# Graph network with a recurrent cell: another order of tile preparation and of the last units

### What is the reference?

```python
h = relu(layernorm(x))                      # (64, 128, 128)
A = (adj != 0)
for l in range(5):
    m   = h @ weight[l]
    agg = einsum('bij,bid->bjd', A, m)
    i_r, i_z, i_n = split(agg @ w_ih.T + b_ih, 3)
    h_r, h_z, h_n = split(h @ w_hh.T + b_hh, 3)
    r, z = sigmoid(i_r + h_r), sigmoid(i_z + h_z)
    n = tanh(i_n + r * h_n)
    h = (1 - z) * n + z * h
out = x + h * mask[..., None]
```

### What was edited?

Tiles 4 to 7 are prepared every 4 units instead of every 3, tiles 8 to 15 every 5 as before, in 9 stages instead of 10; the moments of tiles 4 to 7 are taken two units before stage 0. The copy that splits a tile into 16-bit halves becomes two copies in two units. Loads of adjacency and input move to stages 3 and 4, the transposes to stage 5, and results of earlier tiles are stored one unit later. The masks of tiles 12 and 13 are multiplied by GpSimd as those of earlier tiles are; tiles 14 and 15 are put together from two parts, x + mask z h on GpSimd and mask (z - 1) n on VectorE; and the last unit's tanh, product, subtraction and store work on halves of 256 columns. In the last unit the reset gate's products come first.

```diff
-FINISH = 3
-STAGES = 10
+FINISH = 4
+STAGES = 9
...
-    END = at[starts[-1], LAST]
+    END = N - 2
...
-        gap = 3 if t < starts[1] + GROUPS[1] else SPREAD
+        gap = 4 if t < starts[2] else SPREAD
         prep[t] = min(at[t, 0] - STAGES, prep[t + 1] - gap if t + 1 < TILES else N)
...
+    measured = {prep[t] - (2 if t < starts[2] else 0): t for t in prep}
...
-    storing = {adds[t] + 1: t for t in ends}
-    fetching = {ends[t] - FETCH: [t] for t in ends}
-    fetching.setdefault(N - FINISH - FETCH, []).append(TILES - 1)
+    storing = {adds[t] + 1 + (t < starts[-1]): t for t in ends if t < TILES - 2}
+    fetching = {ends[t] - FETCH: [t] for t in ends if t < TILES - 2}
+    for K, t in enumerate((TILES - 2, TILES - 1), N - FINISH - 1):
+        fetching.setdefault(K - FETCH, []).append(t)
...
# SyncE
-                if K in tile_at_stage[0]:
-                    load_adj(tile_at_stage[0][K])
-                    if tile_at_stage[0][K] + FIRST < TILES:
-                        load_x(tile_at_stage[0][K] + FIRST)
-                if K in tile_at_stage[6]:
-                    transpose_first(tile_at_stage[6][K])
-                    transpose_halves(tile_at_stage[6][K])
+                if K in tile_at_stage[5]:
+                    transpose_first(tile_at_stage[5][K])
+                    transpose_halves(tile_at_stage[5][K])
+                if K in tile_at_stage[3]:
+                    load_adj(tile_at_stage[3][K])
+                if K in tile_at_stage[4] and tile_at_stage[4][K] + FIRST < TILES:
+                    load_x(tile_at_stage[4][K] + FIRST)
...
+            sp.wait_ge(last_out, 1)
+            sp.dma_start(out_t[TILES - 2], x_out[:, (TILES - 2) % FRING]).then_inc(stored[(TILES - 2) % FRING], 16)
+            sp.wait_ge(last_out, 2)
+            sp.dma_start(half_of(out_t[TILES - 1], 0), half_of(x_out[:, (TILES - 1) % FRING], 0)).then_inc(
+                stored[(TILES - 1) % FRING], 16)
...
# TensorE, last_products
+                s_product(K, 0, ps_r).then_inc(r_mm, 1)
                 s_product(K, 1, ps_z).then_inc(z_mm, 1)
-                s_product(K, 0, ps_r).then_inc(r_mm, 1)
...
# ScalarE
+            def last_gate_n(K, half):
+                act.wait_ge(npre_done, K + 1)
+                nc.scalar.activation(last_n[half][:, 0:TILE // 2], half_of(ps_in[K % 2], half), ACT.Tanh, bias=b_ih[:, 2:3],
+                                     scale=unscale[:, 0:1]).then_inc(n_done, 1)
...
+                if K in tile_at_stage[2]:
+                    layernorm(tile_at_stage[2][K], 0)
                 if K in tile_at_stage[3]:
-                    layernorm(tile_at_stage[3][K], 0)
+                    layernorm(tile_at_stage[3][K], 1)
                 if K in tile_at_stage[4]:
-                    layernorm(tile_at_stage[4][K], 1)
+                    natural_high(tile_at_stage[4][K])
+                if K in tile_at_stage[4]:
+                    split(tile_at_stage[4][K], 0)
                 if K in tile_at_stage[5]:
-                    natural_high(tile_at_stage[5][K])
-                if K in tile_at_stage[6]:
-                    split(tile_at_stage[6][K])
+                    split(tile_at_stage[5][K], 1)
...
# VectorE
-                if K in tile_at_stage[0]:
-                    moments(tile_at_stage[0][K])
+                if K in measured:
+                    moments(measured[K])
...
                 for half in range(2):
-                    if K in tile_at_stage[8 + half]:
-                        join(tile_at_stage[8 + half][K], half)
+                    if K in tile_at_stage[7 + half]:
+                        join(tile_at_stage[7 + half][K], half)
...
-                if 0 < K < N - 1:
+                if 0 < K < END:
                     new_state(K)
+                elif K == END:
+                    masked_open(K)
+                    open_n(K)
+                    result(K)
                 elif K:
                     masked_open(K)
-                    last_result(K)
-                if END <= K < N - 1:
-                    masked_state(K)
+                    last_open_n(K, 0)
+                    last_open_n(K, 1)
+                    last_result(K, 0)
+                    last_result(K, 1)
...
# GpSimd
+                if END > K - 1 >= at[starts[-1], LAST]:
+                    masked_result(units[K - 1][0])
                 kept(K)
-                if K == N - 1:
+                if K >= END:
                     kept_result(K)
-                    final(TILES - 2)
...
-                if K == N - FINISH:
-                    masked_last_h()
+                if K in (N - FINISH - 1, N - FINISH):
+                    masked_last_h(K - N + FINISH + TILES - 1)
```

More of the change, by code:

```diff
@@ L149, in gnn_kernel @@
         ps_s, ps_t, ps_f = bank("ps_s"), bank("ps_t"), bank("ps_f")
+        last_n = (ps_f, ps_s)
+        last_mask = (ps_f, ps_t)
         x_loaded = [sem(f"x_loaded{i}") for i in range(XRING)]
@@ L178, in gnn_kernel @@
         zh_done, masked, out_done = sem("zh_done"), sem("masked"), sem("out_done")
-        last_masked, last_h_masked, last_kept, open_done, last_out, last_hn_mm, mask_moved = sem("last_masked"), sem("last_h_masked"), sem("last_kept"), sem("open_done"), sem("last_out"), sem("last_hn_mm"), sem("mask_moved")
+        last_h_masked, last_kept, open_done, last_out, last_hn_mm, mask_moved = sem("last_h_masked"), sem("last_kept"), sem("open_done"), sem("last_out"), sem("last_hn_mm"), sem("mask_moved")
         h_hi_done, h_lo_done = sem("h_hi_done"), sem("h_lo_done")
@@ L183, in block_of, with half_of @@
             return tile_ap[:, q * P:(q + 1) * P]
+        def half_of(tile_ap, half):
+            return tile_ap[:, half * TILE // 2:(half + 1) * TILE // 2]
         def h_hi(t):
@@ L232, in transpose_halves @@
             def transpose_halves(t):
-                sp.wait_ge(split_done, t - FIRST + 1)
+                sp.wait_ge(split_done, 2 * (t - FIRST + 1))
                 if t - FIRST >= 2:
@@ L286, in _ @@
                     load_ends(t)
+            sp.wait_ge(last_out, 1)
[3 more added lines that the diff above has]
+                stored[(TILES - 1) % FRING], 16)
             for f in range(FRING):
-                sp.wait_ge(stored[f], 16 * len(range(f, TILES, FRING)))
+                sp.wait_ge(stored[f], 16 * (len(range(f, TILES, FRING)) + (f == (TILES - 1) % FRING)))
         @block.tensor
@@ L323, in h_products @@
                     pe.wait_ge(h_lo_done, inner[at[t, l - 1]])
-                if K == N - 1:
-                    pe.wait_ge(z_done, K)
-                    h_product(K, 1, ps_z)
                 if K:
@@ L329, in h_products @@
                 h_product(K, 0, ps_r)
[L330 to L334, removed]
+                if K:
+                    pe.wait_ge(z_done, K)
+                h_product(K, 1, ps_z)
+                if K == N - 1:
                     last_products(K)
@@ L460, in transposed, with split @@
                 nc.scalar.activation(h[:, t % RING], ps_t[:], ACT.Relu).then_inc(h_init, 1)
-            def split(t):
-                act.wait_ge(h0_done, 2 * t + 2)
+            def split(t, half):
+                act.wait_ge(h0_done, 2 * t + 1 + half)
                 if t - FIRST >= 2:
                     act.wait_ge(halves_loaded[t % 2], 16 * ((t - FIRST) // 2))
-                nc.scalar.copy(halves[:, t % 2], h0[:, t % LN].bitcast(U16).rearrange("p (c b) -> p b c", b=2)).then_inc(
-                    split_done, 1)
+                nc.scalar.copy(halves[:, t % 2, :, half * TILE // 2:(half + 1) * TILE // 2],
+                               h0[:, t % LN, half * TILE // 2:(half + 1) * TILE // 2].bitcast(U16).rearrange(
+                                   "p (c b) -> p b c", b=2)).then_inc(split_done, 1)
             def s_high(K):
@@ L498, in v_high, with move_mask @@
                 nc.scalar.activation(v_hi[:, l], folded(l)[:, 0:CG], ACT.Copy, scale=scale[:, 0:1]).then_inc(v_hi_done, 1)
[L500 to L505, removed]
+            def move_mask(t):
+                f = t % FRING
+                act.wait_ge(ends_loaded[f], 32 * (t // FRING + 1))
+                act.wait_ge(v_lo_done, L)
+                nc.scalar.copy(last_mask[t % 2][:], mask_in[:, f]).then_inc(mask_moved, 1)
             def store_last():
                 t = TILES - 1
-                act.wait_ge(last_out, 1)
-                act.dma_start(out_t[t], x_out[:, t % FRING]).then_inc(stored[t % FRING], 16)
+                act.wait_ge(last_out, 3)
+                act.dma_start(half_of(out_t[t], 1), half_of(x_out[:, t % FRING], 1)).then_inc(stored[t % FRING], 16)
             def squares(weights, begin, sums):
@@ L550, in _ @@
                 else:
+                    gate_r(K)
                     gate_z(K)
-                    gate_r(K)
-                    move_mask()
                 if K == 1:
@@ L557, in _ @@
                     state_high(K - 1)
+                if K in (N - 4, N - 3):
+                    move_mask(K - N + TILES + 2)
```

(62 more changed lines are left out.)

### Where does the old version spend its time?

The page is one execution under the profiler, slowest core; times in us unless marked ns, Lnnn a source line. Parts: engine busy times, 40 slices in busy tenths (PEclk is TensorE's granted clock), DMA queues, the critical chain, the costliest instruction groups (busy, mean ns, idle before and its releaser), DMA issues.

```text
span 369.2 us, 6528 instructions
## 1 busy us (share of the span) xinstructions
PE 360.0 (98%) x2125; PEld 181.1 (49%) x2125; DVE 322.8 (87%) x588; ACT 299.8 (81%) x495; POOL 263.6 (71%) x261
## 2 busy tenths in 40 slices
PE   7999999999999999999999999999999999999992
PEld 3455555544454555555545455555545555555541
DVE  4977898899889999999999999999998988787886
ACT  5997788998879988888877889899877767777753
POOL 3765758889578878787656878888756777755574
PEclk9999999999999999999999999999999999999998
DMA  8634443857662693939624384756834543349522
GB/s 245 211 59 86 115 97 76 170 126 151 152 115 45 147 180 78 228 68 200 169 42 105 64 197 85 164 123 158 151 94 112 130 99 59 89 100 231 124 57 85
DMA packets 108512, 46.03 MB, mean 125 GB/s; under 512 B 97728, under 2 KB 98112, under 8 KB 108480
## 3 DMA queue, kind: packets, MB, share of 16 engines
q1 hardware_dynamic: 108336, 45.37, 55.3%
q10 hardware_dynamic: 144, 0.26, 0.2%
HBM read 17.57 MB, written 4.19 MB: 59 GB/s over the span
## 4 chain that ended last, share of the span: by engine, by line
PE 90%; DVE 4%; DMA 2%; POOL 2%; issue 1%; ACT 1%; DVEq 0%; POOLq 0%
PE ps_r L293 9%; PE ps_z L294 9%; PE ps_z L293 9%; PE ps_r L294 9%; PE ps_z L295 9%; PE ps_r L295 9%; PE ps_s L366 5%; PE ps_s L367 5%; PE ps_in L295 4%; PE ps_hn L294 4%; PE ps_in L293 4%; PE ps_in L294 4%; PE ps_hn L295 4%; PE ps_hn L293 4%; DMA hp<-nat 1%
## 5 line engine op out<-in xcount | busy, mean ns | idle before, releaser
L816 POOL TENSOR_TENSOR zh<-z,h 128x512 f32<-128x512 f32 x80 | 101.9, 1273 | 81.4 <-ACT z L484 81.3
L478 ACT ACTIVATE r<-ps_r,b_sum,unscale 128x512 f32<-128x512 f32 x80 | 62.2, 778 | 37.9 <-PE ps_r L295 37.5
L488 ACT ACTIVATE ps_in<-ps_in,b_ih,unscale 128x512 f32<-128x512 f32 x80 | 60.1, 751 | 22.3 <-DVE ps_in L630 21.3
L821 POOL TENSOR_TENSOR hp<-h,hp 128x512 f16<-128x512 f32 x64 | 74.1, 1157 | 0.0
L624 DVE SCALAR_TENSOR_TENSOR rhn<-ps_hn,b_hn,r 128x512 f32<-128x512 f32 x80 | 59.8, 748 | 10.3 <-ACT r L478 9.8
L630 DVE TENSOR_TENSOR ps_in<-ps_in,rhn 128x512 f32<-128x512 f32 x80 | 56.0, 700 | 11.5 <-PE ps_in L295 6.7
L484 ACT ACTIVATE z<-ps_z,b_sum,unscale 128x512 f32<-128x512 f32 x80 | 61.6, 770 | 0.7 <-PE ps_z L295 0.7
L641 DVE TENSOR_TENSOR h<-zh,ps_in 128x512 f32<-128x512 f32 x76 | 52.2, 687 | 8.5 <-DVE ps_in L636 0.5
L636 DVE SCALAR_TENSOR_TENSOR ps_in<-z,ps_in 128x512 f32<-128x512 f32 x79 | 54.7, 692 | 5.6 <-ACT ps_in L488 5.6
L618 DVE TENSOR_TENSOR s_lo<-ps_s,s_hi 128x512 f16<-128x512 f32 x80 | 54.4, 680 | 0.4 <-ACT s_hi L472 0.4
L472 ACT CAST s_hi<-ps_s 128x512 f16<-128x512 f32 x80 | 46.6, 583 | 0.0
(11 more groups left out here) (115 smaller groups left out, 745.0 us busy)
## 6 DMA issues: line engine op xcount, KB each, us to landing
x_in<-in_x SPq DMA_DIRECT2D x16, 256.0 KB, 3.8
adj_in<-in_adj SPq DMA_DIRECT2D x16, 256.0 KB, 3.4
x_out<-in_xT SPq DMA_DIRECT2D x16, 256.0 KB, 3.1
mask_in<-in_mask_row SPq DMA_DIRECT2D x16, 256.0 KB, 3.8
out<-x_out SPq DMA_DIRECT2D x15, 256.0 KB, 2.7
nat<-hp SPq DMA_TRANSPOSE x64, 3.1
fold_in<-in_fold_lhs SPq DMA_DIRECT2D x1, 320.0 KB, 3.9
out<-x_out ACTq DMA_DIRECT2D x1, 256.0 KB, 2.1
```

What stands on the lines that cost most here:

```text
L478: nc.scalar.activation(r[:], ps_r[:], ACT.Sigmoid, bias=b_sum[:, 0:1], scale=unscale[:, 0:1]).then_inc(r_done, 1)
L488: nc.scalar.activation(ps_in[K % 2][:], ps_in[K % 2][:], ACT.Tanh, bias=b_ih[:, 2:3], scale=unscale[:, 0:1]).then_inc(n_done, 1)
L816: nc.gpsimd.tensor_tensor(zh[:, K % 2], z[:, K % 2], h[:, t % RING], ALU.mult).then_inc(zh_done, 1)
L821: nc.gpsimd.tensor_tensor(h_lo(t), h[:, t % RING], h_hi(t), ALU.subtract).then_inc(h_lo_done, 1)
```

### What were the times without the change?

| | us |
|---|---|
| median of 3 runs (lowest to highest) | 371.85 (371.11 to 372.35) |
| the profiled execution: its time, its span | 371.11, 369.2 |
| busy: TensorE (PE), weight loads (PEld) | 360.0, 181.1 |
| busy: VectorE (DVE), ScalarE (ACT), GpSimd (POOL) | 322.8, 299.8, 263.6 |

### What was predicted before the run?

TensorE, busy for 360.0 of 369.2 us, was taken as the bound, so only its stalls and what follows its last product could shrink: 371.85 - 0.7 - 0.6 - 0.2 = 370.3 us, range 368.9 to 372.2.

### Faster or slower?

The kernel needs nearly the same time, 0.25% less.

The changed kernel takes 370.85 us (median of 20 runs, 369.72 to 371.77) against 371.86 us before (20 runs, 371.11 to 372.56); the ratio is 0.9975 with a 95% interval of 0.9967 to 0.9983. That is 1.0 us less, a small gain, but clear of the noise.

A forecast was written before the change was run, and what follows sets the result against it.

The forecast's parts named there:

- the more than 0.3% that was thought likeliest: Whole kernel: a gain of over 0.3% was given a chance of 0.58, within 0.3% 0.31, slower 0.11.
- Stalls while tiles 4 to 7 are prepared: From 68.80 to 121.84 us: spacing preparation every fourth unit and splitting one tile's copy would win back 0.7 us of TensorE's stalls.
- the 1.1 us lost: TensorE's loss over twelve units, 53.04 us against 51.9 with little stalling, mostly waiting for s_lo from VectorE.
- the joins of the halves: Units that join halves while tiles 4 to 7 are prepared: these joins stay, so only 0.7 us were counted back.
- Tiles 8 to 15 stall little before and should hardly move: Preparation of tiles 8 to 15: few stalls before the change, so almost no difference in time was expected.
- 0.6 us forecast for the chain: Last units: masks moved to GpSimd, tile 14's masked opening during tanh and the reset gate first would save 0.6 us.
- 0.2 us for the store: Last store, 2.7 us from issue to the span's end: half the bytes through two queues may save 0.2 us.
- the 0.69 us operations in VectorE's chain: Last units: each masked_state puts 0.69 us into the VectorE chain between units; tiles 12 and 13 leave this to GpSimd.
- the extra starts: Last unit in halves: tanh overlaps the product, but additional operation starts and the masked opening eat most of that gain.
- TensorE's wait for the last s_lo: Near the end: TensorE's 0.53 us wait for this VectorE result would shorten.
- The feared delays: GpSimd's masks and keeps delay the last result; split copies delay ScalarE's gates 0.1 us per preparation: 372.9 us; slower, chance 0.11.

### Why was the prediction right in its direction and too high in its gain?

The kernel became 1.0 us faster (370.85 us, forecast 370.3, inside the range), but by 0.25% by the ratio, not by the more than 0.3% that was thought likeliest. The main cause of the measured outcome is the end: the last units, changed alone, made the stretch from unit 77's first s product to the span's end 0.96 us shorter (17.64 to 16.68 us) and the kernel faster (ratio 0.9979, interval 0.9962 to 0.9996). The three profiled executions with the old last units took 17.64 to 17.67 us in that stretch, the three with the new ones 16.61 to 16.69. The preparation, changed alone, gave a ratio of 0.9987 (0.9972 to 1.0001), no gain that can be told from zero, because what it wins around tiles 4 to 7 it loses later to one late transpose.

- **Stalls while tiles 4 to 7 are prepared: 0.7 us forecast.** Measured: 0.65 us (units 12 to 24 from 53.00 to 52.35 us) in the profiled pair. The size came out partly by luck. With the new preparation nearly all of the 1.1 us lost went: 12 units of 4.33 us are 52.0, and three of its five profiled executions took 51.99 to 52.02 us. The forecast kept 0.4 us for the joins of the halves, which those three do not show; instead the pair's 52.35 us holds a wait of 0.66 us for a transposing DMA, which the forecast did not have. Executions with the old preparation took 52.97 to 54.10 us there, so the gain is at times larger.
- **"Tiles 8 to 15 stall little before and should hardly move": this step failed.** The stretch of units 57 to 62, where tiles 14 and 15 are still in preparation, became 0.95 us longer (21.67 to 22.62 us). With the new schedule the fetch of tile 9's input and mask fell into the unit of tile 14's two transposes and was issued ahead of the next transpose that fills `nat`; TensorE waited 1.28 us for that transpose. Two runs from either side show the cause: the same fetch moved alone in the kernel before made a wait of 1.16 us and a ratio of 1.0025, and two such fetches moved one unit later in the changed kernel took the long wait away, left one of 0.51 us a unit later, and brought 369.54 us. The mistake was to look at the engines alone and not at the order in SyncE's queue, which the diff changed through the formulas for `prep`, `ends` and `fetching`. Without this loss the forecast sum would have been met: with the two fetches one unit later the kernel was 2.0 us below the kernel before beside it (1.2 to 2.6 us by the interval of the ratio), where 1.5 us had been forecast.
- **The end: 0.6 us forecast for the chain, 0.2 us for the store.** Measured 0.66 us (14.91 to 14.25 us from unit 77's first s product to the end of the last subtraction) and 0.29 us (2.73 to 2.44 us from there to the span's end). With the masks of tiles 12 and 13 put back on VectorE the stretch was 0.75 us longer, so the 0.69 us operations in VectorE's chain were the right thing to count. With the last unit in one piece it was 0.35 us longer, all but 0.03 us of it in the store: the extra starts do eat what the overlap with tanh wins, as forecast. The two add up to 1.1 us where the whole is 0.95, so they overlap. TensorE's wait for the last s_lo shortened, as forecast: the weight load waited 0.58 us for it, against 1.02. Of the 0.66 us, 0.48 lie ahead of the last unit's first s product and only 0.16 between it and the start of rhn. So the new order of the last gates, which was not tested alone, can have given 0.16 us at most in this pair.
- **The feared delays did not come.** The forecast's way to a slower kernel was a late last result through GpSimd's added work, and gates delayed by some 0.1 us in each of 12 preparations. (Twelve times 0.1 us on 371.85 us is 373.05 us, not the 372.9 us that was named.) GpSimd's last addition ended at 364.54 + 1.26 = 365.80 us, in time for the subtraction at 365.91, and the stretch between units 24 and 57 took 142.97 us before and after.

The Trainium skill, "DMA: Bandwidth & Descriptors", section "Queues, rings and completion order", says that each DMA engine consumes the descriptors of one issuer's ring in order. This trace agrees, as far as one case can: the transpose of `nat` that SyncE issued behind 512 KB of loads landed after 4.6 us, against a median of 3.1 us. In the kernel before, without these loads ahead of it, the same transpose was issued 1.0 us earlier and landed after 3.1 us. In how far order or shared bandwidth made it 1.5 us longer was not separated.

What stays open: the profiled pair accounts for 0.65 us of the 1.0 us between the medians. The remainder may be noise, since 0.65 us is within the interval of the ratio (0.6 to 1.2 us). It would also fit the 1.1 us more that the old preparation took in one execution, but that was seen only once.

### What carries over to other kernels?

Where one queue issues both bulk loads and the transposes that the bottleneck engine waits for, a change of schedule has to be checked for what now stands ahead of each transpose: write out which DMAs each unit issues, in order, before and after. A load that has several units of slack belongs behind the transpose that is needed next, even if that means one unit later; here this was worth 0.9 us by the ratios and 1.3 us by the medians, about as much as the whole change. At the end of a pipelined kernel, first take operations out of the chain that leads from one unit to the next: here two masks in it cost 0.75 us. Splitting the last operations helped here by 0.35 us, nearly all of it through the smaller last store.

### What did the runs show of the hardware that was not expected?

The start of unit 0 varied from 13.49 to 14.93 us between executions of code that is the same there, and followed the landing of the weights `fold_in`, which took 3.5 us in the earliest and 5.0 us in the latest; this alone is more than the effect of the change. Operations on half the columns cost more than half: 0.54 us against 0.75 for tanh, 0.43 against 0.70 for the product and 0.41 against 0.69 for the subtraction. That fits the last chain, which took 2.21 us in halves and 2.24 us in one piece.
